# Scores from two-part fp32r stacks in an adaptive-layernorm transformer block

## The edit

For batches 1 to 3 the queries and keys are stored as fp32r stacks. Each head's 32 rows hold its 16 query channels as a high part and, in the 16 rows that belonged to the other head, as the low part that is left after rounding. The keys' stack holds the high part twice and, in a second plane, the low part twice. Two products per block then add up all four combinations. Even and odd partitions hold the two heads of a group (the weight columns are permuted on the host), the engines write a head's own rows, and four DMAs per tile write the other rows. Each product is 256 columns wide; the 128 columns that causality excludes are computed in the second product of each bank and read by no one. Batch 0 keeps float32.

Beside it, the modulation weights arrive in three loads in place of two, the gates are computed as columns and turned, the bias of the projection is multiplied into the gates as columns, some dummy matmuls (`keep_warm`) are added, and the calls of all engines stand in a new order, some of them on another engine and in other PSUM banks.

```diff
+        q_stack, k_stack = zip(*((sb(f"q_stack{i}", [P, CT, 2, T], F32R), sb(f"k_stack{i}", [P, CT, 2, 2, T], F32R)) for i in range(2)))
+        q_low = sb("q_low", [P, CT, T], F32R)
...
+            def stack_heads(b, t):                                   # SyncE
+                for e in range(2):
+                    own, other = slice(e, P, 2), slice(1 - e, P, 2)
+                    sp.dma_start(q_stack[b % 2][other, t, e, :].bitcast(F32), q_low[own, t, :].bitcast(F32)).then_inc(stacked[b][t], 16)
+                    sp.dma_start(k_stack[b % 2][other, t, :, e, :].bitcast(F32),
+                                 k_stack[b % 2][own, t, :, e, :].bitcast(F32)).then_inc(stacked[b][t], 16)
...
+            def heads_high(b, t, at):                                # ScalarE; VectorE has its own
+                src = bank(at)
+                nc.scalar.activation(q_stack[b % 2][:, t, :, :], twice(src[:, 0:T]), ACT.Identity, bias=q_bias(t))
+                return nc.scalar.activation(k_stack[b % 2][:, t, 0, :, :], twice(src[:, T:2 * T]), ACT.Identity, bias=k_bias(t))
...
+            def heads_low(b, t, at):                                 # VectorE
+                src = bank(at)
+                nc.vector.scalar_tensor_tensor(q_low[:, t, :], src[:, 0:T], q_bias(t), q_stack[b % 2][:, t, 0, :].bitcast(F32),
+                                               ALU.add, ALU.subtract)
+                return nc.vector.scalar_tensor_tensor(k_stack[b % 2][:, t, 1, :, :], twice(src[:, T:2 * T]), k_bias(t),
+                                                      k_stack[b % 2][:, t, 0, :, :].bitcast(F32), ALU.add, ALU.subtract)
...
             def scores_by_query(b, u, at, at2):
...
-                for g in range(4):
-                    rows = slice(ROWS * g, ROWS * (g + 1))
-                    mm(to[g][:, 0:T], q_sb[b % 2][rows, t, P:T], k_sb[b % 2][rows, t, e, :], start=True, stop=False)
-                for g in range(4):
-                    rows = slice(ROWS * g, ROWS * (g + 1))
-                    mm(to[g][:, T:HW], q_sb[b % 2][rows, t, 0:P], k_sb[b % 2][rows, t, e, 0:P], start=False, stop=False)
+                for part in range(1 if b == 0 else 2):
+                    for g in range(4):
+                        rows = slice(ROWS * g, ROWS * (g + 1))
+                        mm(to[g][:, 0:T], q_heads(b, rows, t, e)[:, P:T], k_heads(b, rows, t, part, e), start=(part == 0), stop=False)
+                for part in range(1 if b == 0 else 2):
+                    for g in range(4):
+                        rows = slice(ROWS * g, ROWS * (g + 1))
+                        n = P if b == 0 else T
+                        mm(to[g][:, T:T + n], q_heads(b, rows, t, e)[:, 0:P], k_heads(b, rows, t, part, e)[:, 0:n], start=False, stop=False)
...
             def scores_by_key(b, u, at, at2):
...
+                        if b == 0:
+                            mm(to[g][:, 0:P], k_heads(b, rows, t, part, e)[:, P:T], q_heads(b, rows, t, e)[:, P:T], start=False, stop=False)
+                        else:
+                            mm(whole[g][:, 0:T], k_heads(b, rows, t, part, e)[:, P:T], q_heads(b, rows, t, e), start=False, stop=False)
...
             def load_wmod(i):
-                cols = slice(0, 2 * C) if i == 0 else slice(2 * C, 6 * C)
+                cols = (slice(0, C), slice(2 * C, 6 * C), slice(C, 2 * C))[i]
...
+                        if n == 0 and (j, t) != (1, CT - 1):         # modulation, TensorE
+                            keep_warm(1, NBANKS - 1)
...
             pe.wait_ge(exps_done, 17)
             pe.wait_ge(maxima_done, 29)
+            keep_warm(4, 0)
             scores_by_query(3, 3, 0, 4).then_inc(scores_by_query_done, 1)
```

More of the change, by code:

```diff
@@ L80, in adaln_block @@
         modc = sb("modc", [P, 8, B])
-        gate = sb("gate", [P, B, 2, C])
+        gate = sb("gate", [P, B, 3, C])
         bnst = sb("bnst", [P, 2 * B, QB, 6])
@@ L89, in adaln_block @@
         hT = [sb(f"hT{i}", [P, CT, T]) for i in range(2)]
-        q_sb = [sb(f"q{i}", [P, CT, T]) for i in range(2)]
-        k_sb = [sb(f"k{i}", [P, CT, 2, T]) for i in range(2)]
+        with ExitStack() as first:
+            q_sb = first.enter_context(nc.sbuf_tensor("q0", [P, CT, T], F32))
+            k_sb = first.enter_context(nc.sbuf_tensor("k0", [P, CT, 2, T], F32))
+        q_stack, k_stack = zip(*((sb(f"q_stack{i}", [P, CT, 2, T], F32R), sb(f"k_stack{i}", [P, CT, 2, 2, T], F32R)) for i in range(2)))
+        q_low = sb("q_low", [P, CT, T], F32R)
         vz = [sb(f"vz{i}", [P, QB, H, ROWS]) for i in range(2)]
@@ L219, in _ @@
             load_wmod(1)
+            sp.dma_start(wpr[:, :, :], w_proj.rearrange("(t p) n -> p t n", p=P)).then_inc(wpr_in, 16)
             load_ternary(1)
             load_ternary(2)
[L222 to L230, removed]
+            sp.wait_ge(heads_low_done, 1)
+            stack_heads(1, 0)
+            send_gates()
+            spread_gates()
+            sp.wait_ge(heads_low_done, 2)
+            stack_heads(1, 1)
+            sp.wait_ge(heads_low_done, 3)
+            stack_heads(2, 0)
+            sp.wait_ge(heads_low_done, 4)
+            stack_heads(2, 1)
+            sp.wait_ge(heads_low_done, 5)
+            stack_heads(3, 0)
+            sp.wait_ge(heads_low_done, 6)
+            stack_heads(3, 1)
+            send_out(0)
+            send_out(1)
+            send_out(2)
+            send_out(3)
             sp.wait_ge(out_sent, 16 * QB * B)
@@ L499, in heads_out @@
                 src = bank(at)
-                nc.scalar.activation(q_sb[b % 2][:, t, :], src[:, 0:T], ACT.Identity, bias=bqk[:, t:t + 1])
+                nc.scalar.activation(q_sb[:, t, :], src[:, 0:T], ACT.Identity, bias=bqk[:, t:t + 1])
                 for e in range(2):
-                    last = nc.scalar.activation(k_sb[b % 2][:, t, e, :], src[:, T:2 * T], ACT.Identity,
+                    last = nc.scalar.activation(k_sb[:, t, e, :], src[:, T:2 * T], ACT.Identity,
                                                 scale=bqk[:, 3 * CT + e:3 * CT + e + 1],
@@ new lines, in _ @@
+            weights_bf16(1).then_inc(weights_bf16_done, 1)
+            act.wait_ge(wraw_in[2], 16)
+            weights_bf16(2).then_inc(weights_bf16_done, 1)
+            act.wait_ge(weights_bf16_done, 2)
+            magnitudes(1).then_inc(magnitudes_act, 1)
+            act.wait_ge(turn_gates_done, 1)
+            gate_rows_out(5).then_inc(gate_rows_out_done, 1)
+            act.wait_ge(turn_max_done, 1)
+            shift_out(0, 7).then_inc(shift_out_act, 1)
+            act.wait_ge(group_sums_done, 2)
@@ new lines, in _ @@
+            scales_out(1, 4).then_inc(scales_out_act, 1)
+            act.wait_ge(group_sums_done, 3)
+            scales_out(2, 5).then_inc(scales_out_act, 1)
+            act.wait_ge(group_sums_done, 5)
+            scales_out(4, 0).then_inc(scales_out_act, 1)
+            act.wait_ge(group_sums_done, 6)
+            scales_out(5, 1).then_inc(scales_out_act, 1)
+            act.wait_ge(group_sums_done, 7)
+            scales_out(6, 4).then_inc(scales_out_act, 1)
+            act.wait_ge(project_qk_done, 4)
@@ L856, in heads_out @@
                 src = bank(at)
-                nc.vector.tensor_scalar(q_sb[b % 2][:, t, :], src[:, 0:T], bqk[:, t:t + 1], None, ALU.add)
+                nc.vector.tensor_scalar(q_sb[:, t, :], src[:, 0:T], bqk[:, t:t + 1], None, ALU.add)
                 for e in range(2):
-                    last = nc.vector.tensor_scalar(k_sb[b % 2][:, t, e, :], src[:, T:2 * T],
+                    last = nc.vector.tensor_scalar(k_sb[:, t, e, :], src[:, T:2 * T],
                                                    bqk[:, 3 * CT + e:3 * CT + e + 1],
@@ L1085, in _ @@
             split_maxima(1).then_inc(split_maxima_done, 1)
+            dve.wait_ge(ternary_done, 1)
+            less_weights(0).then_inc(less_weights_done, 1)
+            dve.wait_ge(least_scales_done, 2)
+            above_half(1).then_inc(above_half_done, 1)
+            dve.wait_ge(less_weights_done, 1)
+            plus_weights(0).then_inc(plus_weights_done, 1)
+            dve.wait_ge(turn_heads_done, 1)
+            divided(0, 0, 2).then_inc(divided_done, 1)
+            dve.wait_ge(turn_heads_done, 2)
+            divided(0, 1, 3).then_inc(divided_done, 1)
+            dve.wait_ge(above_half_done, 2)
+            dve.wait_ge(weight_signs_done, 2)
+            scaled(1).then_inc(scaled_done, 1)
+            magnitudes(2).then_inc(magnitudes_dve, 1)
+            dve.wait_ge(scaled_done, 2)
+            ternary(1).then_inc(ternary_done, 1)
             dve.wait_ge(project_out_done, 1)
@@ L1104, in _ @@
-            least_scales(2).then_inc(least_scales_done, 1)
+            dve.wait_ge(least_scales_done, 3)
+            above_half(2).then_inc(above_half_done, 1)
+            dve.wait_ge(turn_heads_done, 3)
+            divided(1, 0, 0).then_inc(divided_done, 1)
+            dve.wait_ge(turn_heads_done, 4)
+            divided(1, 1, 2).then_inc(divided_done, 1)
```

(214 more changed lines are left out.)

1058 lines of the change are left out of this document (470 added, 588 removed).

## The program it belongs to

```python
mod = (silu(c) @ wmod).reshape(B, 6, 1, -1)
sa, ca, ga, sb, cb, gb = (mod[:, i] for i in range(6))
ga = (2 * (ga >= 0) - 1) * maximum(abs(ga), 0.25)          # gb likewise
h = layernorm(x) * (1 + ca) + sa
q, k, v = split(h @ w_attn + b_attn)                       # 16 heads of 16
att = softmax(where(causal, q @ k.T * 0.25, -inf))
x = x + ga * ((att @ v) @ w_proj + b_proj)
h = layernorm(x) * (1 + cb) + sb
g, u = split(h @ ternary(w_gate_up).T)
hid = silu(g) * u                                          # 1024 wide
x = x + gb * (rms_norm(hid) @ ternary(w_down).T)
```

## Where the time went without the edit

| | us |
|---|---|
| median of 2 runs | 165.32 (163.23 to 167.4) |
| the profiled execution | 164.16 |
| its span | 162.4 |
| TensorE busy (matmuls) | 151.9, 94% of the span |
| VectorE busy | 118.4, 73% |
| ScalarE busy | 92.9, 57% |
| GpSimd busy | 88.4, 54% |

### One profiled run, no edit

The page is one execution under the profiler, slowest core; times in us unless marked ns, Lnnn a source line. Parts: engine busy times, 40 slices in busy tenths (PEclk is TensorE's granted clock), DMA queues, the critical chain, the costliest instruction groups (busy, mean ns, idle before and its releaser), DMA issues.

```text
span 162.4 us, 4475 instructions
## 1 busy us (share of the span) xinstructions
PE 151.9 (94%) x1932; PEld 129.0 (79%) x1934; DVE 118.4 (73%) x222; ACT 92.9 (57%) x149; POOL 88.4 (54%) x94
## 2 busy tenths in 40 slices
PE   6789999999996899999999999989999999999991
PEld 2567675887784578899999899976778999999990
DVE  1459796999889998999961997736533584777744
ACT  3117997889212797514673416688871475855810
POOL 5234279209999756000999400498794304875551
PEclk9999995999999999999999999999999999999998
DMA  4999950150000000000000000000200001000101
GB/s 135 353 399 416 374 167 4 34 232 2 4 0 4 0 4 0 4 0 0 4 0 2 4 0 4 0 4 0 65 4 6 0 6 63 0 0 4 65 0 65
DMA packets 6091, 9.86 MB, mean 61 GB/s; under 512 B 820, under 2 KB 4788, under 8 KB 5688
## 3 DMA queue, kind: packets, MB, share of 16 engines
q1 hardware_dynamic: 5512, 9.50, 16.4%
q10 hardware_dynamic: 560, 0.07, 0.3%
HBM read 8.52 MB, written 1.06 MB: 59 GB/s over the span
## 4 chain that ended last, share of the span: by engine, by line
PE 83%; DVE 8%; ACT 3%; DMA 3%; issue 1%; SPq 0%; DVEq 0%
PE PS L1467 18%; PE PS L1366 9%; PE PS L1485 7%; DVE nparts L874 6%; PE PS L1437 6%; PE PS L1411 5%; PE PS L1384 5%; PE PS L1374 4%; PE PS L1457 3%; PE PS L1345 3%; DMA wmod_sb<-in_wmod 3%; PE PS L1322 2%; PE PS L1392 2%; PE PS L1495 2%; PE PS L1445 2%; ACT probs L517 2%
## 5 line engine op out<-in xcount | busy, mean ns | idle before, releaser
L874 DVE TENSOR_REDUCE nparts<-PS 128x6 f32<-128x768 f32 x32 | 29.0, 949 | 4.0 <-PE PS L1392 4.0
L1467 PE MATMUL PS<-h2p,wguT 128*128 128x256 f32 x240 | 31.0, 287 | 0.0
L1467 PEld LDWEIGHTS PS<-h2p,wguT 128*128 128x128 f32 x240 | 29.5, 192 | 0.3
L517 ACT ACTIVATE probs<-PS 128x768 f32<-128x768 f32 x32 | 24.0, 821 | 4.3 <-PE PS L1420 3.8
L296 POOL TENSOR_TENSOR wg<-wpr,gate 128x512 f32<-128x512 f32 x4 | 9.7, 2440 | 20.5 <-PE PS L1457 13.4
L291 POOL TENSOR_SCALAR_AFFINE_SELECT probs<-probs 128x1024 f32<-128x1024 f32 x12 | 15.1, 1269 | 3.7 <-ACT probs L517 3.7
L312 POOL TENSOR_TENSOR hsq<-hsq 128x512 f32<-128x512 f32 x11 | 15.0, 1360 | 2.7 <-ACT hsq L547 2.5
L533 ACT ACTIVATE sg<-PS 128x512 f32<-128x512 f32 x15 | 8.8, 589 | 13.1 <-PE PS L1467 13.1
L1366 PE MATMUL PS<-hT,wqk 128*128 128x256 f32 x64 | 15.2, 385 | 0.7 <-ACT hT L486 0.7
L242 POOL TENSOR_TENSOR hp<-hb,hp 128x512 fp32r<-128x512 f32 (+1 forms) x7 | 8.8, 1252 | 12.2 <-ACT hp L542 12.0
L921 DVE TENSOR_TENSOR hb<-sg,PS 128x512 f32<-128x512 f32 x15 | 10.2, 685 | 5.3 <-ACT sg L533 5.0
(11 more groups left out here) (132 smaller groups left out, 318.0 us busy)
## 6 DMA issues: line engine op xcount, KB each, us to landing
wraw<-in_w_gate_up SPq DMA_DIRECT2D x2, 1024.0 KB, 11.0
xs<-in_x SPq DMA_DIRECT2D x4, 256.0 KB, 6.5
wmod_sb<-in_wmod SPq DMA_DIRECT2D x1, 1024.0 KB, 10.6
wraw<-in_w_down SPq DMA_DIRECT2D x1, 1024.0 KB, 15.4
gate<-gates SPq DMA_DIRECT2D x1, 1024.0 KB, 5.5
out_x<-ob SPq DMA_DIRECT2D x8, 128.0 KB, 1.9
wmod_sb<-in_wmod SPq DMA_DIRECT2D x1, 512.0 KB, 4.3
wqk<-in_w_attn SPq DMA_DIRECT2D x1, 512.0 KB, 6.1
```

The lines of the kernel that those rows point to most:

```text
L517: return nc.scalar.activation(probs[:, u, 2 * h:2 * h + 2, :], two_banks(at)[:, :, 0:HW], ACT.Exp, scale=SCALE)
L874: return nc.vector.tensor_reduce(nparts[b % 2][:, u, 2 * h:2 * h + 2, 0:3], two_banks(at)[:, :, 0:HW].rearrange("p a (k n) -> p a k n", n= ...
L1467: last = mm(bank(at + g)[:, i * T:(i + 1) * T], wguT[:, n % CT, col:col + P], h2p[:, n // CT, n % CT, :], start=(n == 0), stop=(n == 2 * C ...
```

## Measured

Slower: a run takes 3.4% more time than it did.

The changed kernel takes 169.45 us (median of 11 runs, 168.82 to 170.99), the kernel before 165.58 us (median of 10 runs in the same series). The ratio is 1.0335, with an interval of 1.028 to 1.039: slower, where faster was forecast. The kernel before spreads from 163.23 to 169.36 us, and the ratio is taken from its undisturbed runs, which lie near 164 us.

What follows compares the result with a forecast made beforehand. The prediction took the matmul engine to bound the kernel where the change acts. From 165.3 us it took 9.1 for products and 1 for the opening, added 3 given back: 158 us, 8 times in 10 between 153 and 164.

Steps and rivals of the forecast that it cites:

- TensorE as idle only between 40 and 60 us: Whole span: the matmul engine is busy 94%, idle only there, about 2.6 us, with the vector engine's maxima on the chain.
- The products save 0.38 us a call, 9.1 us in all: Score calls of batches 1 to 3: 0.86 us becomes four fp32r turns of 0.12, 0.48 us; 24 calls save 9.1 us.
- The gate columns change little: Gate columns, named together with the value bias: claimed to change little, with no time given in the sum.
- Some 3 us are given back, where maxima and exponentials set the pace: Stretch near 50 us and last scores: vector-engine low parts let maxima and exponentials set the pace; 3 us back.
- VectorE's extra passes: Low parts for six tiles of batches 1 to 3: two passes of some 0.5 and 0.9 us, about 8 us.
- The opening gives 1 us: Kernel start: first modulation products wait for a 4.28 us load, now in two parts; about 1 us gained.
- The way to the other side, transfers in the open, 176 us: Six tiles' low parts and doubling transfers unhidden add 19.8 us, giving 176 us; slower by over 2% had chance 0.09.

## Afterwards

### Why the prediction was wrong

The forecast was 158 us, from 153 to 164, and the kernel took 169.45, slower than the 165.58 of before. The main cause is that everything beside the cheaper products cost more than these products won. Two steps of the forecast failed. It sized the saving of the products at 9.1 us, where they save TensorE 4.3 us and the end 2.5. And it put at nothing three things that the diff brings: the new order of the calls, which cost 2.9 us, the half clock behind the gate columns and other narrow products, 2.3 us, and the added dummy matmuls, 2.0 us. The first step put right alone gives 165.3 - 2.5 - 1 + 3 = 164.8 us, about the time before, so it is the second that made the kernel slower. In the profiles TensorE's useful work fell by 4.1 us, and its waiting, idle time and dummy matmuls together, rose from 14.4 to 23.5 us. The forecast also read TensorE as idle only between 40 and 60 us; these are 2.6 us of 10.5, and most of the others lie at the start and the end.

- *The products save 0.38 us a call, 9.1 us in all.* This term was mis-sized by half. A call fell from 0.86 to 0.68 us, so 24 calls save 4.3 us. The rate was right: a turn of four row groups comes every 0.12 us, as one full-height product does. The comparison was not. The 0.86 us of before is a whole call, of which about 0.20 us is paid once, on its first turn, and the forecast set it against four turns of 0.12 us without this part. After the change the first two turns take 0.44 us and the last two 0.24. What the first turn waits for was not isolated. The Trainium skill, "TensorE: Matmul & The Clock Gate", section "LDWEIGHTS (loading the stationary operand)", says that a 32-row weight load takes as long as a 128-row one. The trace agrees: 184 ns in the median for 32 rows here, 192 ns for 128; a call has 16 such loads either way. With the cheaper products alone put into the old order, without the low parts, the ratio to the kernel before was 0.985, so 2.5 of the 4.3 us reached the end.
- *The gate columns change little.* They cost TensorE the same 1.9 us as the gate rows, but this step failed in its effect. Products of four columns kept TensorE as busy as wide ones (3.36 of 3.50 us) and yet the granted clock fell from 2.4 to 1.2 GHz behind them. The kernel before has one such set of sixteen, and its clock fell for 3.4 us; the changed kernel has two, and its clock fell for 6.8 us, so the second set, the later modulation, took 3.50 us in place of 1.95. Widening both sets to 128 columns, with the same loads, kept the clock at full speed there and took 2.3 us off (167.48 to 165.17, both without the added dummies). The Trainium skill, "TensorE: Matmul & The Clock Gate", section "What's actually happening", says that the default state is throttled and that activity releases it. The trace agrees at its end, where the clock falls to 0.50 at 165.5 us, behind the last product. In the set-up part TensorE's busy time was the same with narrow and with wide products, so it did not show why one fell.
- *Dummies.* They were in the diff and had no term in the sum. Leaving the 23 added ones out took off 2.0 us of the estimated 4.9 us that they last. Those that stand behind a wait and ahead of scores push the scores back.
- *Some 3 us are given back, where maxima and exponentials set the pace.* That TensorE would wait for maxima and exponentials was right; the size and the reason were not. The forecast took the reason to be VectorE's extra passes, which it sized well (0.48 and 0.74 us in place of 0.5 and 0.9), though VectorE's busy time rose by 6.8 us and not by 3. With the low parts left out the kernel was only 0.7 us faster. What waits is TensorE in the new order: without stacks, without added dummies and at full clock it took 166.02 us, 1.018 of the kernel before, with 3.9 us of TensorE's waits for maxima and 2.1 us for exponentials, against 0.7 and 0.9 us before. It moves batch 1's scores by query in among batch 0's scores by key, and a second one of batch 3's four calls behind the first scores by key of batch 2. This run also has the changed kernel's opening and gates, which were not taken apart from the order.
- *The opening gives 1 us.* The first projection started at 8.94 us in place of 9.46, so 0.5 us; whether any of it reached the end is not shown.
- *The way to the other side, transfers in the open, 176 us.* It did not happen: no transfer stands on the changed kernel's chain, though the writing of one tile's parts does, for 2.5 us. With the stacks in the old order it does happen: 179.31 us, with 6.5 us from the first high part to the first product.

Added up from the kernel before, in the medians and ratios of the runs: the order 2.9 us, the stacks 1.1 us off, the half clock 2.3 us and the dummies 2.0 us, together 6.1 us; the ratio of 1.0335 is 5.5 us. The terms come from several series of runs, so they add up only roughly. Whether a better order could hide the stacks' 6.5 us without the waits was not tried, and what in the order costs its 1.8% is shown by stretch and by what TensorE waits for, but not call by call.

### What to carry to other kernels

Price both sides of a swap in the same way: a whole call holds a part that is paid once, here 0.20 us, which the interval of a running stream leaves out. When a cheaper operation needs preparation, count how long its operand is on the way, here 6.5 us, and ask what the order must give up to hide that; a change that moves the order has the order's own waits as a term. Let filler matmuls stand before a wait, not behind it. Where the granted clock falls behind sparse set-up products, try them wider.

### What the runs showed of the hardware

Four row groups of 32 x 256 fp32r products come every 0.12 us, the interval of one 128-row product, once a call is under way; at the half clock one call's turns came every 0.21 to 0.22 us. By the chain, a call's first turn behind other work takes about 0.2 us more, in float32 as in fp32r. Four bf16 products of the same width take 0.11 us. Sixteen four-column float32 instructions kept TensorE busy for 1.92 us, at one weight load each, and about 1 us later the clock went to 0.50; the same sixteen at 128 columns took 2.02 us and it stayed at 1.00. A transfer of 64 or 128 KB between partitions landed in 1.9 to 2.1 us, and each took about 0.6 us to issue, so four in a row took longer to issue (some 2.3 us) than one took to land.
